# A recommendation tower on one core: vectors in two places, rows held for two tiles, and the next tile's gram in quarters between six products each

## What was changed

`vecs` gets a second place, and tile t uses place t % 2. `rows` holds two tiles of gathered rows instead of four; a gather for tile t waits until the rows of tile t-2 in its place have been turned. The gram is cut into four parts of 64 products instead of eight of 32. The gram of tile 0 stands after chunks 1, 3, 5 and 7 of the last look-up, and the first two turns of tile 1 after its chunks 0 and 2. In the loop, tile t+1's gram parts stand between six of the first layer's column products, the other six, three quarters of the second layer, and its last quarter with the dense products; two turns are for tile t+2. ScalarE places tile t+2's known vectors in one copy while tile t is in its first layer. The pieces with `FIELDS_OF` change nothing here: the number of one-hot fields is even, so each couple has two.

```diff
+HELD_TILES = 2
-PARTS = 8
+PARTS = 4
+
+GRAM_AFTER = [1, 3, 5, 7]
+def row_place(t, i):
+    return NL + t % HELD_TILES * NG + i
...
-        rows = sb("rows", [P, NL + TILES * NG, D])
+        rows = sb("rows", [P, NL + HELD_TILES * NG, D])
-        vecs = sb("vecs", [P, P, SLOTS])
+        vecs = sb("vecs", [P, 2, P, SLOTS])
...
+                    if t >= HELD_TILES:
+
+                        pool.wait_ge(turned, NFIRST + (t - HELD_TILES) * NGROUPS + u + 1)
                     for i in GROUPS[u]:
-                        gather(GATHER_FIELDS[i], NL + t * NG + i, rows_landed[u])
+                        gather(GATHER_FIELDS[i], NL + t * NG + i, row_place(t, i), rows_landed[u])
...
-            def layer1(t, turn_at={}):
-                for c in range(PAIR_CHUNKS):
+            def layer1(t, sums):
+
+                for c, n in sums:
                     pe.wait_ge(pairs_saved[c], t + 1)
-                    if c in turn_at:
-                        turn(t + 1, turn_at[c])
-                    for n in range(N1):
...
-            look_up(5, 0)
+            between = {k: [lambda part=part: gram(0, part)] for part, k in enumerate(GRAM_AFTER)}
+            between[0] = [lambda: turn(1, 0)]
+            between[2] = [lambda: turn(1, 1)]
+            look_up(5, between)
...
                 if t > 0:
-                    layer2(t - 1, range(2 if last else 3, N1))
+                    layer3(t - 1)
                 if not last:
-                    turn(t + 1, 0)
-                    turn(t + 1, 1)
-                if t > 0:
-                    layer3(t - 1)
+                    turn(t + 1, 2)
+                    turn(t + 1, 3)
                 turn_pairs(t)
                 if last:
-                    layer1(t)
+                    layer1(t, sums)
                     layer2(t, range(N1))
                     layer3(t)
                 else:
-                    layer1(t, {1: 2, 2: 3})
+                    layer1(t, sums[:6])
+                    pe.wait_ge(pairs_saved[2], t + 1)
                     gram(t + 1, 0)
-                    layer2(t, [0])
+                    layer1(t, sums[6:])
                     gram(t + 1, 1)
-                    layer2(t, [1])
+                    if t > 0:
+                        pe.wait_ge(y_saved, t)
+                    layer2(t, range(0, 3))
+                    if t + 2 < TILES:
+                        turn(t + 2, 0)
                     gram(t + 1, 2)
-                    if t + 1 < TILES - 1:
-                        layer2(t, [2])
+                    layer2(t, range(3, N1))
+                    dense(t + 1, range(N1))
+                    if t + 2 < TILES:
+                        turn(t + 2, 1)
                     gram(t + 1, 3)
-                    for n in range(N1):
-                        pe.wait_ge(h1_saved[0], t * N1_DVE + N1_DVE)
-                        pe.wait_ge(h1_saved[1], t + 1)
-                        dense(t + 1, [n])
-                        gram(t + 1, 4 + n)
...
             save_turn(0, 3)
+            save_turn(1, 0)
+            save_turn(1, 1)
+            place(1, slice(0, NE + 1))
             save_look_up(5)
+            act.wait_ge(look_saved, COUPLES)
+            place(1, slice(NE + 1, KNOWN)).then_inc(known_placed, 1)
...
             for t in range(TILES):
-                if t > 0:
-                    save_h2(t - 1, 0)
-                    save_h2(t - 1, 1)
                 if t < TILES - 1:
-
-                    act.wait_ge(gram_done, t + 1)
-                    save_turn(t + 1, 0)
-                    save_turn(t + 1, 1)
-                    place(t + 1, slice(0, NE + 1))
+                    save_turn(t + 1, 2)
                     if t > 0:
                         save_y(t - 1)
-                    save_turn(t + 1, 2)
-                    place(t + 1, slice(NE + 1, KNOWN)).then_inc(known_placed, 1)
                     save_turn(t + 1, 3)
                 else:
                     save_y(t - 1)
                     save_last_layer1()
+                if t + 2 < TILES:
+
+                    act.wait_ge(gram_done, t + 1)
+                    place(t + 2, slice(0, KNOWN)).then_inc(known_placed, 1)
                 save_h1(t)
-            save_h2(TILES - 1, 1)
+                if t + 2 < TILES:
+                    save_turn(t + 2, 0)
+                    save_turn(t + 2, 1)
+                if t < TILES - 1:
+                    save_h2(t, 0)
+                save_h2(t, 1)
             save_y(TILES - 1)
```

More of the change, by code:

```diff
@@ L33 @@
 KNOWN = NO + 1
-COUPLES = NO // 2
+COUPLES = -(-NO // 2)
 EARLY_COUPLES = NE // 2
 CHUNKS = [-(-VOCAB[ONEHOT_FIELDS[2 * c]] // 125) for c in range(COUPLES)]
+FIELDS_OF = [min(2, NO - 2 * c) for c in range(COUPLES)]
 CHUNK0 = [sum(CHUNKS[:c]) for c in range(COUPLES + 1)]
@@ L195, in wide_of @@
         def wide_of(c):
-            return (ids_wide if c < SPREAD else wide_int)[:, c % WIDE, :, samples(c)]
+            return (ids_wide if c < SPREAD else wide_int)[:, c % WIDE, 0:FIELDS_OF[c], samples(c)]
         def samples(c):
@@ L236, in wide_dma @@
                         sp.wait_ge(onehot_ready[1], act_rows(c - WIDE))
-                sp.dma_start(wide_int[:, c % WIDE, :, :].rearrange("p f b -> p (f b)"),
-                             ids_onehot[2 * c * BATCH:2 * (c + 1) * BATCH].rearrange("(o n) -> o n", o=1)
-                             .to_broadcast([P, 2 * BATCH])).then_inc(wide_landed[c - SPREAD], 16)
+                n = FIELDS_OF[c] * BATCH
+                sp.dma_start(wide_int[:, c % WIDE, 0:FIELDS_OF[c], :].rearrange("p f b -> p (f b)"),
+                             ids_onehot[2 * c * BATCH:2 * c * BATCH + n].rearrange("(o n) -> o n", o=1)
+                             .to_broadcast([P, n])).then_inc(wide_landed[c - SPREAD], 16)
             wide_dma(2)
@@ L270, in _, with gather @@
                                allow_small_or_imprecise_dtypes=True).then_inc(neg_ready, 1)
-            def gather(field, at, landed):
-                nc.gpsimd.indirect_dma_start(rows[:, at, :], None, tables[field],
+            def gather(field, at, place, landed):
+                nc.gpsimd.indirect_dma_start(rows[:, place, :], None, tables[field],
                                              bass.IndirectOffsetOnAxis(ap=ids_rows[:, at:at + 1], axis=0)
@@ L279, in _ @@
                 for i in FIRST_GROUPS[u]:
-                    gather(LATE_FIELDS[i], i, first_landed[u])
+                    gather(LATE_FIELDS[i], i, i, first_landed[u])
             for t in range(TILES):
@@ L310, in row_made, with look_up @@
                     pe.wait_ge(onehot_ready[0], dve_rows(c, k))
-            def look_up(c, gram_tile=None):
+            def look_up(c, between={}):
                 n = CHUNKS[c]
@@ L317, in look_up @@
                     row_made(c, k)
-                    for f in range(2):
+                    for f in range(FIELDS_OF[c]):
                         pe.wait_ge(high_ready, 2 * c + f + 1)
@@ L329, in look_up @@
                     mm.then_inc(chunk_done, 1)
-                    if gram_tile is not None and k < PARTS:
-                        gram(gram_tile, k)
+                    for step in between.get(k, ()):
+                        step()
             def turn_first(u):
@@ L349, in rows_at @@
             def rows_at(t, i):
-                return rows[:, NL + t * NG + i, :]
+                return rows[:, row_place(t, i), :]
             def dense(t, ns):
@@ L363, in gram @@
                     for j in range(4):
-                        v = vecs[:, j * JQ + bq, :]
+                        v = vecs[:, t % 2, j * JQ + bq, :]
                         q = bq % QB
@@ L374, in turn_pairs @@
                     nc.tensor.transpose(pairs_bank(c), pairs[:, c * P:(c + 1) * P], ident[:]).then_inc(pairs_turned, 1)
-            def layer1(t, turn_at={}):
-                for c in range(PAIR_CHUNKS):
+            def layer1(t, sums):
+                for c, n in sums:
                     pe.wait_ge(pairs_saved[c], t + 1)
-                    if c in turn_at:
-                        turn(t + 1, turn_at[c])
-                    for n in range(N1):
[L382 to L387, removed]
+                    mm = nc.tensor.matmul(mlp_ps[:, n // N1_DVE, h_cols[n % N1_DVE]], w1_sb[:, c, n * P:(n + 1) * P],
+                                          pairs_t[:, c, :], start=False, stop=(c == PAIR_CHUNKS - 1),
+                                          skip_group_check=True)
+                    if c == PAIR_CHUNKS - 1 and n >= N1_DVE - 1:
+                        mm.then_inc(h1_done, 1)
             def layer2(t, ns):
@@ L431, in _ @@
             dense(0, range(N1))
+            sums = [(c, n) for c in range(PAIR_CHUNKS) for n in range(N1)]
             for t in range(TILES):
@@ L470, in make_onehot @@
                     dve.wait_ge(chunk_done, at - RING + 1)
-                nc.vector.tensor_scalar(onehot[:, at % RING, :, samples(c)], wide_of(c),
```

(28 more changed lines are left out.)

## The program it belongs to

```python
e = jnp.stack([tbl_0[ids[:, 0]], ..., tbl_25[ids[:, 25]]], axis=1)      # 512 x 26 x 128
combined = jnp.concatenate([e, r_dense_x[:, None, :]], axis=1)          # 512 x 27 x 128
z = jnp.einsum('bfd,bgd->bfg', combined, combined)[:, TRIU_I, TRIU_J]   # 512 x 351
h = jnp.concatenate([z, r_dense_x], axis=1)
h = jnp.maximum(h @ W_top1 + b_top1, 0.0)     # 479 x 512
h = jnp.maximum(h @ W_top2 + b_top2, 0.0)     # 512 x 256
y = h @ W_top3                                # 256 x 1
```

## Where the time went without the edit

| what | value |
|---|---|
| median of three executions | 117.71 us (117.08 to 117.89) |
| the profiled execution | 117.68 us, span 115.9 us |
| TensorE products / weight loads, busy | 100.4 us (87%) / 82.9 us (72%) |
| VectorE, ScalarE, GpSimd, busy | 62.9, 53.5 and 66.4 us |
| granted TensorE clock | 1.0 of full speed |
| gathers (indirect DMA), busy | 62 issues, 65.3 us |
| a gather, start to landing, from 80 us on | 2.9 us median |
| gram products | 1024, 14.1 us |

### One profiled run, no edit

One profiled execution on the slowest core, in us unless ns is written; L12 is line 12 of the kernel. 1 busy time (PEld: TensorE's weight loads), 2 busy tenths in 40 slices (PEclk: granted clock), 3 DMA queues, 4 the chain that ended last, 5 costly groups with the idle time before them and its releaser, 6 DMA issues.

```text
span 115.9 us, 3477 instructions
## 1 busy us (share of the span) xinstructions
PE 100.4 (87%) x1526; PEld 82.9 (72%) x1526; DVE 62.9 (54%) x120; ACT 53.5 (46%) x71; POOL 66.4 (57%) x72
## 2 busy tenths in 40 slices
PE   0559999999999979969996987999799997796992
PEld 0317888888879959957775886787788786674880
DVE  2199999898899999998206211026200622005121
ACT  4378007956972962990002692029900596002212
POOL 3777778877776787777767777777770000000000
PEclk9999999999999999999999999999999999999999
DMA  2999998879889961201212211222211000000000
GB/s 39 334 415 388 388 386 290 294 226 309 258 261 245 363 243 45 68 25 51 72 47 51 71 45 51 68 51 51 67 52 23 6 0 0 6 6 6 0 0 1
DMA packets 5321, 15.35 MB, mean 132 GB/s; under 512 B 1749, under 2 KB 1749, under 8 KB 5306
## 3 DMA queue, kind: packets, MB, share of 16 engines
q1 hardware_dynamic: 3170, 10.53, 26.2%
q0 software_dynamic: 1984, 4.07, 12.2%
q10 hardware_dynamic: 152, 0.53, 1.2%
HBM read 15.12 MB, written 0.00 MB: 130 GB/s over the span
## 4 chain that ended last, share of the span: by engine, by line
PE 67%; ACT 12%; DVE 11%; DMA 4%; issue 3%; SPq 0%; ACTq 0%
PE mlp_ps L303 17%; PE look_ps L303 16%; PE gram_ps L366 10%; PE look_ps L396 8%; DVE low L484 7%; PE mlp_ps L354 5%; ACT vecs L563 5%; DMA table<-tab_dram 4%; PE mlp_ps L382 4%; ACT vecs L574 4%; PE turn_ps L345 3%; DVE onehot L471 3%; PE look_ps L404 2%; ACT high L552 2%; ACT known L557 1%
## 5 line engine op out<-in xcount | busy, mean ns | idle before, releaser
L273 POOL DMA_INDIRECT rows<-tbl_dram,ids_rows x62 | 65.3, 1054 | 19.6 <-issue 18.6
L471 DVE TENSOR_SCALAR onehot<-ids_wide,row_ids 128x768 fp32r<-128x768 int32 (+2 forms) x50 | 33.6, 717 | 4.7 <-ACT ids_wide L546 2.5
L492 DVE STREAM_TRANSPOSE dots<-gram_ps 128x864 f32<-128x864 f32 x4 | 4.3, 1082 | 27.7 <-PE gram_ps L366 27.7
L303 PE MATMUL look_ps<-onehot,high 128*128 128x512 f32 (+1 forms) x52 | 16.0, 416 | 2.0 <-ACT high L552 1.1
L366 PE MATMUL gram_ps<-vecs 128*27 128x27 f32 x1024 | 14.1, 190 | 4.1 <-ACT vecs L574 2.1
L366 PEld LDWEIGHTS gram_ps<-vecs 128*27 128x27 f32 x1024 | 10.5, 104 | 9.4 <-issue 4.3
L303 PE MATMUL mlp_ps<-onehot,high 128*128 128x384 f32 (+1 forms) x56 | 15.1, 371 | 1.3 <-DVE onehot L471 1.3
L484 DVE TENSOR_TENSOR low<-table,high 128x1024 fp32r<-128x1024 f32 (+1 forms) x12 | 15.7, 1352 | 0.1
L303 PE MATMUL mlp_ps<-onehot,low 128*128 128x384 f32 (+1 forms) x56 | 14.2, 355 | 0.0
L303 PEld LDWEIGHTS look_ps<-onehot,high 128*128 128x128 f32 x52 | 10.2, 208 | 5.1 <-DVE onehot L471 3.3
L552 ACT CAST high<-table 128x1024 fp32r<-128x1024 f32 (+1 forms) x12 | 13.2, 1155 | 1.2 <-DMA table<-tab_dram 1.2
(11 more groups left out here) (40 smaller groups left out, 76.1 us busy)
## 6 DMA issues: line engine op xcount, KB each, us to landing
table<-tab_dram SPq DMA_DIRECT2D x6, 640.0 KB, 5.9
table<-tab_dram SPq DMA_DIRECT2D x5, 512.0 KB, 6.9
ids_wide<-ids_onehot_dram SPq DMA_DIRECT2D x4, 512.0 KB, 5.7
rows<-tbl_dram,ids_rows POOLq DMA_INDIRECT x62, 4.1
w_sb<-w_dram SPq DMA_DIRECT2D x1, 768.0 KB, 8.0
table<-tab_dram ACTq DMA_DIRECT2D x1, 512.0 KB, 5.5
w_sb<-w_dram SPq DMA_DIRECT2D x1, 512.0 KB, 9.0
known<-xt_dram SPq DMA_DIRECT2D x1, 256.0 KB, 8.5
```

Source lines behind the costliest of these rows:

```text
L273: nc.gpsimd.indirect_dma_start(rows[:, at, :], None, tables[field], bass.IndirectOffsetOnAxis(ap=ids_rows[:, at:at + 1], axis=0)).then_inc ...
L303: return nc.tensor.matmul(look_banks(c)[:, f, samples(c)], part(2 * c + f)[:, k, :], onehot[:, (CHUNK0[c] + k) % RING, f, samples(c)], sta ...
L471: nc.vector.tensor_scalar(onehot[:, at % RING, :, samples(c)], wide_of(c), row_ids[:, (CHUNKS[c] - 8) // 2, k:k + 1], None, ALU.is_equal). ...
L492: nc.vector.transpose(dots[:], gram_ps[:, :, 0:QB * SLOTS].rearrange("p h (q g) -> p g h q", g=SLOTS)).then_inc(dots_ready, 1)
```

## Expected

The prediction took TensorE to bound the kernel. Its terms, 0.3 - 1.1 - 0.2 - 0.8 = -1.8 us, gave 115.9 us, between 114.4 and 117.5, with 0.66 on faster by over 1%.

## On the chip

Run time went down by 5.0%.

| what | before | after |
|---|---|---|
| median device time | 117.49 us (117.08 to 117.89, four executions) | 111.60 us (111.07 to 112.00, four executions) |
| ratio | 1 | 0.9502, 95% interval 0.9456 to 0.9547 |
| span of the profiled execution | 115.9 us | 109.7 us |
| ScalarE, busy | 53.5 us | 54.3 us |
| TensorE products, busy | 100.4 us | 97.6 us |

The account below looks back on a forecast made before the run.

Parts of the forecast that it names:

- the price of a change: TensorE alternating gram and other products: about 0.12 us a change; four fewer give 0.5 us a tile.
- the waiting set against the gain: Moving the second layer's quarter and two turns into the loop adds back about 0.8 us of waiting per steady tile.
- the stalls kept as they were: Stretch of 14.90 us: its 0.8 us fall assumes the 1.06 us stall within a gram and its like stay.
- The wait for ScalarE: Before every tile's gram, TensorE waits 0.62 us for ScalarE's copy of the last vectors; two places remove it.
- fixed by the pack: After the last gram, VectorE's transpose and pack set the first layer's start, 2.68 us on, whatever TensorE does.
- The stretch behind the last gram: After the last gram's end nothing changes, as pack sets the end again.
- The prediction's own terms for a steady tile: Middle loop tile: 0.62 us wait gone, 0.5 us fewer changes, about 0.8 us waiting back; stated gain 0.2 us.
- the stretch of 14.90 us: Last stretch, no turns for two tiles ahead left: falls by 0.8 us if the stalls stay.
- The rival that the prediction named: Grams of 64 products starve for instructions: one more 1.06 us stall in each of three tiles, 119.1 us; slower by over 1% 0.08.
- The look-up: Last look-up takes two turns (0.87 us); four changes fewer at about 0.15 us pay 0.6; grows by 0.3 us.
- gathers would not be held up: Gathers of rows in the loop are not delayed, their vectors being turned long before; no size given.
- 0.3 longer, then 1.1, 0.2, 0.8 and nothing shorter: Last look-up +0.3, first stretch to gram end -1.1, steady tile -0.2, last stretch -0.8, behind it nothing: -1.8 us.

Follow-up runs that it names:

- shifted by 256 instructions: Kernel before plus 64 unneeded small products ahead of the last look-up, all in one group of output partitions; 120.08 us, ratio 1.0231.
- The shift by 128: Kernel before plus 32 unneeded small products ahead of the last look-up, spread over four groups; 117.13 us, ratio 0.9983.

## Looking back

### Why the prediction was wrong

The main cause of the 5.89 us is two halves that add up. Cutting the gram of a tile in four parts instead of eight, alone, took 2.85 us off; giving the vectors a second place, alone, took 2.78 us off; both together in the old order of work gave 111.87 us, the whole change 111.60 us. The first half saves 15 changes between gram and other products at 0.20 us each, the second three waits of TensorE for ScalarE, 2.1 us in all; its other 0.7 us go with shorter stalls. The prediction had both mechanisms. It failed in three terms of its sum: the price of a change, the waiting set against the gain, and the stalls kept as they were.

**The bound was right.** The prediction took TensorE to bound the loop and looked for gains in idle time, alternation and filled waits. TensorE was busy 87% of the span before and 89% after, and the span fell by what it waited and alternated.

**The price of alternation was too low.** The prediction took 0.13 us for an instruction and 0.12 us for a change of kind, by comparing 4 instructions in 0.64 us with 8 in 1.16 us. But the 8 followed a wait for VectorE, not a gram, and carry a start of their own. Of pieces that all follow a gram, 4 take 0.64, 8 take 1.09 and 12 take 1.53 us: 0.11 us each and 0.20 us for the change. At 0.20 us the 15 changes come to 3.0 us, at 0.12 us to 1.8; the cut alone gave 2.85 us by the medians, with an interval of 1.4 to 3.3 us by the ratio, which holds both. Cutting the changed kernel's gram in eight again cost 3.41 us for 16 changes, 0.21 us each, where 0.12 us would give 1.9.

**The wait for ScalarE was nearly right and wrongly cancelled.** The prediction gave 0.62 us a tile for it. The kernel before waited 0.89, 0.62 and 0.61 us, 2.1 us in all, and with the second place alone none of the three waits is left. But the prediction set 0.8 us of new waiting a tile against its gains: the second layer's last quarter and two turns had filled the time in which VectorE packs the pairs, and were said to leave a hole there while lengthening the loop. The sign of that holds, the size does not. With quarters and two places in both, the steady tile took 12.3 us in the old order and 12.5 in the new, 0.2 us more: 0.5 us more from the first layer to the end of the gram, less 0.3 us from the last gram to the first layer. The prediction took the latter, 2.68 us, as fixed by the pack. From the start of VectorE's transpose it was 2.58 us before (90.58 to 93.16), and 2.31 us after (88.41 to 90.72, and 99.64 to 101.95, where TensorE idles 0.92 us in it): TensorE's own work, not the pack, had set the last 0.27 us. The stretch behind the last gram, where nothing was to change, became 0.4 us shorter. (The prediction's own terms for a steady tile, 0.62 + 0.5 - 0.8, make 0.3 and not the 0.2 us it states, and 0.8 us is not worked out from a row.)

**The stalls were kept in the sum.** TensorE stopped for 0.26, 0.68 and 1.06 us within grams with nothing to wait for that the trace shows. The prediction left the latter two in the stretch of 14.90 us and gave it 0.8 us less; it fell by 3.64 us to 11.26, and neither stall is in its trace. Their 1.74 us are the largest part of the miss in that stretch, as the trace of one execution shows it. That they hang on the position in the stream of instructions was shown by moving it: shifted by 256 instructions the two stayed at the same products with 0.67 and 1.06 us, by 128 they left them. That the changed kernel lost them is, as far as the runs show, luck of position. The shift by 128 did not make the kernel measurably faster (ratio 0.9983, 0.9931 to 1.0034), so what the stalls cost in an average execution is open. The rival that the prediction named, more stalls with longer grams, did not come about: five of the sixteen quarters take 0.81 to 0.90 us instead of 0.67, about 1.0 us in all against 2.0 us of stalls before.

**The look-up was nearly right.** The prediction had it grow by 0.3 us, two turns less four changes at 0.15 us; it grew by 0.1 us (10.63 to 10.72), as 8 x 0.11 less 4 x 0.20 gives. That gathers would not be held up was right: tile 3's rows were turned without a wait for them.

By stretches, the prediction's 0.3 longer, then 1.1, 0.2, 0.8 and nothing shorter, stand against 0.1 longer in the look-up, then 1.5, 0.9, 3.6 and 0.4 us shorter. Of the 4.1 us missing, an estimate from the figures above puts 1.2 us on the price (15 x 0.08) and 1.0 us on the stalls; how the rest divides between waits and moved work is not separated by these runs.

### What to carry to other kernels

Price a change between small and full products from pieces that follow the same kind of neighbour and differ only in length; a piece behind a wait carries a start of its own and makes the change look cheap. Here, with TensorE as the bound, fewer and longer runs of the small products and a second buffer for what they read were separate gains that added up; trying each alone showed it. Work that is moved out of a wait costs its own length only less what the wait shrinks by, 0.5 less 0.3 us here. Idle time inside a dense stretch for which the trace shows no cause is not to be taken as fixed: here 128 more instructions ahead of it moved it and changed its length.

### What the hardware showed that was not expected

- **Stalls by position in the stream of instructions.** The kernel before stops for 0.68 and 1.06 us inside a run of like products with nothing to wait for that the trace shows; 125 instructions and as many weight loads lie between the two. The instruction queue's reads, 12 with 0.20 MB in all, include one in each of the windows 98 to 100 and 102 to 104 us, ahead of the two. The Trainium skill, Runtime: NRT & Kernel Launch, section "Instruction fetch mechanics", says that an engine's instructions come in blocks of 256 and that crossing from one to the next is mostly hidden. The trace agrees with the 256, since a shift of that length left both stalls in place and half of it did not. If the stalls are such crossings, it differs on the hiding, with up to 1.06 us exposed where gram instructions follow each other at 11 ns. That late reads are what TensorE waits for is argued, not shown: the changed kernel has such reads in the windows 92 to 94, 96 to 98 and 100 to 102 us too, and no stall there.
- **Small products in one group of partitions.** 128 instructions with 27 columns, all writing the same group of output partitions, took 3.63 us, 28 ns each; 64 with the same operands over four groups in turn took 0.92 us, 14 ns each, and 32 of the gram over four groups take 0.35 us, 11 ns each. The Trainium skill, TensorE: Matmul & The Clock Gate, section "Wait — 56ns, not 53.3ns?", has a floor of about 25 ns from start to start; the run in one group agrees, and the runs over four groups go below it.
